# Graph convolution with a mixture-of-experts layer: six uneven routing groups, an earlier first group, and a pause of the experts beside the last routing

**Trace summary.** The page is one execution under the profiler, slowest core; times in us unless marked ns, Lnnn a source line. Parts: engine busy times, 40 slices in busy tenths (PEclk is TensorE's granted clock), DMA queues, the critical chain, the costliest instruction groups (busy, mean ns, idle before and its releaser), DMA issues.

```text
span 1700.3 us, 24698 instructions
## 1 busy us (share of the span) xinstructions
PE 1240.4 (73%) x6776; PEld 1065.8 (63%) x6776; DVE 930.8 (55%) x2945; ACT 712.6 (42%) x1890; POOL 1100.6 (65%) x1123
## 2 busy tenths in 40 slices
PE   5797776776763699987498888368988569980891
PEld 2576665665653588876377777257877458870790
DVE  7779996666662455554355555345555444532331
ACT  5640003555542556654355564335554435530220
POOL 5227777777777777756777777777777777305103
PEclk9985556788877799999699999679998879995896
DMA  9355974474473678764578784368886468632763
GB/s 324 129 149 170 362 250 129 126 242 126 131 219 119 189 237 249 240 196 132 171 240 257 239 260 140 124 201 244 258 255 184 131 198 274 214 120 86 228 225 97
DMA packets 208178, 334.39 MB, mean 197 GB/s; under 512 B 37500, under 2 KB 137667, under 8 KB 206635
## 3 DMA queue, kind: packets, MB, share of 16 engines
q1 hardware_dynamic: 147883, 183.22, 32.4%
q0 software_dynamic: 52608, 142.00, 29.5%
q10 hardware_dynamic: 7552, 7.60, 1.4%
HBM read 259.10 MB, written 79.99 MB: 199 GB/s over the span
## 4 chain that ended last, share of the span: by engine, by line
PE 30%; DVE 20%; POOL 19%; ACT 12%; issue 12%; DMA 6%; ACTq 1%; SPq 1%; DVEq 0%; POOLq 0%
POOL ring L426 11%; PE ps L770 9%; PE ps L832 8%; ACT keep L922 7%; PE ps L819 7%; POOL slot_inputs L460 5%; DVE work L1154 4%; DVE work L1150 3%; PE ps L724 3%; DMA ring<-h_rows,recs 3%; ACT L947 2%; DMA big<-in_L_ffn_W_dram 1%; DVE work L1147 1%; POOL work L474 1%; DVE S L1222 1%
## 5 line engine op out<-in xcount | busy, mean ns | idle before, releaser
L426 POOL DMA_INDIRECT ring<-h_rows,recs x792 | 772.6, 976 | 241.3 <-issue 233.7
L922 ACT ACTIVATE keep<-lockb,coef 128x128 f32<-128x128 f32 x882 | 349.9, 480 | 327.8 <-DVE coef L1215 327.8
L770 PE MATMUL ps<-ring,S 128*128 128x256 f32 x1584 | 400.2, 412 | 42.8 <-DVE S L1222 42.8
L770 PEld LDWEIGHTS ps<-ring,S 128*128 128x128 f32 x1584 | 325.0, 208 | 97.4 <-DVE S L1222 45.9
L1222 DVE SCALAR_TENSOR_TENSOR S<-iota_row,coef,keep 128x128 f32<-128x128 f32 x882 | 295.6, 352 | 86.9 <-ACT keep L922 59.1
L819 PE MATMUL ps<-work,big 128*128 128x128 f32 x2128 | 274.7, 285 | 4.2 <-DMA big<-in_L_ffn_W_dram 3.1
L832 PE MATMUL ps<-big,work 128*128 x1064 | 256.4, 384 | 24.1 <-ACT work L947 22.3
L819 PEld LDWEIGHTS ps<-work,big 128*128 128x128 f32 x2128 | 263.2, 201 | 6.4 <-DMA big<-in_L_ffn_W_dram 4.6
L832 PEld LDWEIGHTS ps<-big,work 128*128 128x128 f32 x1064 | 193.7, 192 | 50.6 <-issue 29.5
L1324 DVE TENSOR_TENSOR work<-ps,b_b 128x256 f32<-128x256 f32 x133 | 56.4, 424 | 295.8 <-PE ps L832 293.1
L947 ACT ACTIVATE work<-ps,param_cols 128x128 f32<-128x128 f32 x532 | 149.2, 370 | 154.2 <-PE ps L819 153.1
(11 more groups left out here) (208 smaller groups left out, 1160.6 us busy)
## 6 DMA issues: line engine op xcount, KB each, us to landing
big<-in_L_ffn_W_dram SPq DMA_DIRECT2D x133, 512.0 KB, 5.1
big<-slot_inputs SPq DMA_DIRECT2D x133, 128.0 KB, 4.0
slot_outputs<-work SPq DMA_DIRECT2D x133, 128.0 KB
ring<-h_rows,recs POOLq DMA_INDIRECT x792, 3.7
h_rows<-ring SPq DMA_DIRECT2D x7, 899.5 KB, 5.3
xw<-x_rows SPq DMA_DIRECT2D x49, 128.0 KB, 4.1
x_rows<-xw SPq DMA_DIRECT2D x49, 128.0 KB, 4.0
work<-x_rows SPq DMA_DIRECT2D x49, 128.0 KB, 3.0
```

The lines of the kernel that those rows point to most:

```text
L426: g.indirect_dma_start(places[q][:, u, :], None, h_dram, bass.IndirectOffsetOnAxis(ap=idx[:, half * UN + u, 0:1], axis=0)).then_inc(gather ...
L770: pe.matmul(ps[:, w % 2, 0:D], S[:, t % NS, :], places[place_of[i]][:, u, 0:D], start=(c == 0), stop=(c == COLS - 1)).then_inc(messages_up, 1)
L922: act.activation(keep[:, i % 2, u, :], lockb[:, w % NLOCKB, :], ACT.Identity, scale=coef[:, i % 2, 5, u:u + 1], bias=coef[:, i % 2, 4, u:u ...
```

**Timings so far.**

- median of 3 runs: 1699.03 us (1698.3 to 1700.09)
- the profiled execution's own time: 1702.28 us
- its span in the profile: 1700.3 us
- TensorE busy (matmuls): 1240.4 us, 73%
- VectorE busy: 930.8 us, 55%
- ScalarE busy: 712.6 us, 42%
- GpSimd busy: 1100.6 us, 65%
- granted TensorE clock, mean: 0.844
- indirect fetches of h rows, the ring's main group: 792, 976 ns each

**Computes.**

```python
# x (6250,256); src, dst, edge_weight (106250 edges, sorted by dst)
h = layernorm(x) @ W_eff.T                          # W_eff: W pruned by a threshold from the norms of the columns
msg = edge_weight[:, None] * h[src]
# messages with a norm under 0.1 of the mean norm are dropped, unless the node is locked or the edge is a loop
msg = where((norm(msg) < 0.1 * mean_norm) & ~lock, 0, msg)
x = x + segment_sum(msg, dst) + b
# mixture of experts, 8 experts, 256 -> 512 -> 256, top 2
xn = layernorm(x) * gamma + beta
logits = xn @ Wr + br
w = softmax(top2(logits))
for e in range(8):
    y += (gelu(xn @ W1[e] + b1[e]) @ W2[e] + b2[e]) * w_full[:, e]
x = x + y
```

**Patch.** There are six groups of 6, 10, 10, 9, 8 and 6 windows in place of five of 12, 11, 10, 9 and 7. By 2G + 7 for the full groups, and 21 and 19 tiles for the last ones, the expert tiles are 19 + 27 + 27 + 25 + 23 + 19 = 140 in place of 31 + 29 + 27 + 25 + 21 = 133. The 5 ring places in `big` are used for packs 0 to 11 alone and no longer up to pack 23, so that W2 and the tiles of the first group can be there from then on. Slots follow from the constants: the tiles of the first group begin at slot 23 and no longer at slot 33. The first four groups take two tiles a slot, the fifth 2.5 (12 steps in slots 92 to 96), then no step in slots 97 to 99, and its other 13 steps in slots 100 to 104; the sixth takes three a slot in slots 105 to 111. Before, the fourth group took three a slot in slots 90 to 98 and the fifth three a slot in slots 103 to 110. W1 is asked for two tiles ahead and no longer one, in the same three buffers. The queue asks for the row block of the next combination one combination earlier.

```diff
-EARLY = 24
+EARLY = 12
 SPILL = (20, 21, 22, 23)
 NS = 12
 NREC, NLOCKB, NX, NXG, NXO, NXR, NW1 = 8, 4, 4, 16, 3, 4, 3
-GROUPS = (12, 11, 10, 9, 7)
-SCATTER_LAGS = (8, 5, 5, 5, 4)
-FFN_LAG = 2
-FFN_RATES = (2, 2, 2, 3, 3)
+GROUPS = (6, 10, 10, 9, 8, 6)
+SCATTER_LAGS = (15, 5, 5, 5, 5, 4)
+BEGIN_LAGS = (12, 7, 7, 7, 7, 6)
+FFN_RATES = (2, 2, 2, 2, 2.5, 3)
+QUIET = 3
 COMBINE_LAG = 3
...
     for g in range(len(GROUPS)):
-        slot = max(slot, last_pack[g] + SCATTER_LAGS[g] + FFN_LAG)
+        slot = max(slot, last_pack[g] + BEGIN_LAGS[g])
         begin_at.append(slot)
-        left = list(range(tiles_of[g] + 2))
-        while left:
-            take = FFN_RATES[g]
-            steps[slot] = [(g, j) for j in left[:take]]
-            left = left[take:]
+        first, j = slot, 0
+        while j < tiles_of[g] + 2:
+            if PACKS - 1 <= slot < PACKS - 1 + QUIET:
+                first += 1
+            else:
+                upto = min(math.floor((slot - first + 1) * FFN_RATES[g]), tiles_of[g] + 2)
+                steps[slot] = [(g, k) for k in range(j, upto)]
+                j = upto
             slot += 1
         done_at.append(slot - 1)
...
                     for j in range(3):
                         load_rows(g, j)
                     load_w1(g, 0)
+                    load_w1(g, 1)
...
                 def load_x2(w):
+                    sp.wait_ge(x2_out[w % NX], 16 * (w // NX + 1))
                     if w >= NXO:
                         sp.wait_ge(out_out[w % NXO], 16 * (w // NXO))
...
                     for w in combine_in.get(i, ()):
-                        sp.wait_ge(x2_out[w % NX], 16 * (w // NX + 1))
-                        load_x2(w)
+                        if w == 0:
+                            load_x2(0)
+                        if w + 1 < WINDOWS:
+                            load_x2(w + 1)
                     for g, j in steps.get(i, ()):
...
-                        if j + 1 < tiles_of[g]:
-                            load_w1(g, j + 1)
+                        if j + 2 < tiles_of[g]:
+                            load_w1(g, j + 2)
```

More of the change, by code:

```diff
@@ L1 @@
+import math
 from contextlib import ExitStack
```

**Effect.** The edit saved 0.51% of the run time.

| | kernel before | changed kernel |
|---|---|---|
| median | 1700.12 us (6 runs) | 1690.99 us (6 runs) |
| ratio to before | | 0.9949, 95% interval 0.9936 to 0.9961 |
| span in the profile | 1700.3 us | 1688.8 us |

The change makes the kernel about 9 us faster, where 41 us were forecast; the time lies outside the range of 1636 to 1686 us.

A forecast was written before the change was run, and what follows sets the result against it. GpSimd's fetches were taken to set the pace up to about 1385 us, TensorE from there. The last pack's product at 1475 us plus a tail of 183 us gave 1658 us, 1636 to 1686 us in eight cases of ten.

The forecast's parts named there:

- The last fetch of h rows: GpSimd's queue before the last pack: its 65 DMAs left at 1385 us, issued back to back, would be out at 1467 us.
- The saving forecast at the late slots: Late slots carry none to 2.5 tiles, before three, so the last pack's product comes 26 us earlier.
- slots that it took to be bound by GpSimd: Where most of the 13 more steps and seven more tiles were put; fetches set the pace up to about 1385 us.
- The last pack's product: End of the last pack's product on TensorE: expected at about 1475 us, where it was 1501 us.
- Behind the last pack: Tail after the last pack's product: 17 us to the scatter, 133 us of steps, 33 us of combinations; 183 us, before 197.
- the fifth group's tiles in the wait for the last scatter: Behind the last pack, the fifth group's other 13 steps fill the wait, where TensorE's time was idle before.
- The counter-case: Smaller ring and experts from slot 23 block early, last pack stays at 1501 us, W1 binds the tail: 1721 us; slower 0.05.

**Why the prediction was wrong.**

The prediction was 1658 us, 41 us under before; measured were 1691 us, 9 us under before. It got the direction, and missed the size. Its sum was 1475 us to the end of the last pack's product and 183 us behind it. Measured in the profile were 1512 and 176 us.

**The last fetch of h rows: the step that failed.** It was taken that GpSimd, with as many DMAs as before ahead of the last pack, issues the last of them at about 1467 us once TensorE no longer holds it up late. The count was right (1123 GpSimd instructions in both), and without the change the last fetch of h rows really starts at 1462 us. But the forecast took GpSimd's position at 1385 us over from the kernel before, and the change made it stand still earlier: 47.6 us of idle time ahead of the last fetch in place of 21.7 us. The fetch starts at 1488 us. The saving forecast at the late slots was one of TensorE's time; there GpSimd is now the later of the two. With this, the forecast put the tiles that it moved and added into slots that it took to be bound by GpSimd, at no price. In the first group's slots that was not so, as the next paragraph shows. It had also read that GpSimd hardly waits for anyone; the kernel before already had one wait of 17.3 us (at 770 us) at the second group's scatter.

**The main cause of the missing gain.** The expert tiles of the first group now stand in slots 23 to 33. Two tiles and a pack cost TensorE 12.9 us a slot, GpSimd needs 11.3 us a pack. GpSimd gets ahead, comes to the scatter of the second group, and waits 33 us for a routing that TensorE is not yet up to. With 1.5 tiles a slot in the first group, a slot costs TensorE 11.0 us, the routing is done 22 us sooner and the wait is 10.5 us. The last fetch comes 27 us sooner, and the kernel takes 1663.5 us instead of 1691.0 us. So 22.5 of the 33 us are TensorE's pace in these slots, shown with all 140 tiles and the seven-place ring left as they are; that run also has the first group's combinations three slots later in GpSimd's order, behind the entry with this wait, and which of the two saved another 5 us of idle time is not separated. Of the smaller ring only one wait of 5.6 us is seen; a kernel with the larger ring, or with fewer tiles, was not run. The scatter moved three slots later by itself doesn't help: GpSimd stood 37.5 us at the first group's fetch of results instead, and the kernel took 1694.0 us. Whether moving both would have won the time as well was not run.

The 10.5 us that are left can't come from TensorE's pace in these slots, since a slot of 11.0 us is shorter than GpSimd's 11.3 us. Two things in the record would make such a wait, and no run separates them. TensorE stood still for 9.65 us before the first group's first tile, in both kernels, since its rows are scattered only until 469 us. And GpSimd passes slots 20 to 23 without fetching, as these four packs are put by ahead, so it comes into this stretch with a lead.

**The last pack's product: a term that was too small.** It was put 8 us behind GpSimd's last DMA; the measured distance, from the start of the last fetch to the end of the product, is 24 us. Together with the late fetch this is the miss of 37 us (1475 against 1512 us). It isn't a result of the late fetch: with 1.5 tiles a slot in the first group the last fetch starts at 1460.6 us, sooner than the forecast had it, and the last pack's product ends at 1485.1 us, again 24 us later. The chain of waits of the changed kernel shows the distance grow:

```profile
1407.25 3.10 DMA ring<-h_rows,recs
...
1416.54 5.66 PE ps L779 x16
...
1432.34 6.89 DMA ring<-h_rows,recs
...
1444.36 3.42 PE ps L828 x16
...
1448.26 4.00 PE ps L779 x18
```

The first of these packs has no tile step ahead of it, and its product ends 15 us after the start of its last fetch. The second has the fifth group's first tile step ahead of it, and a fetch that lands only after 6.9 us: 20 us. In the four slots from there on TensorE takes 15.0 us a slot (2.5 tiles, busy 27.6 of 30.1 us in two slots), and GpSimd 11 DMAs, 13.9 us, so the distance grows to 24 us. That is read from the trace; a lower rate for this group was not run.

**Behind the last pack.** Here the number was good, but in part by luck: 183 us were given, 176 us measured, where the kernel before takes 199 us. The scatter starts 16.6 us after the last pack (17 were given), the other tiles of the fifth group and those of the sixth take 129 us (133 given), the last combinations 31 us (33 given). But the forecast took the gain to come mainly from the fifth group's tiles in the wait for the last scatter. With all else changed and the two fetches ahead left out, the end comes 195 us after the last pack's product, only 5 us less than before. With the two fetches ahead alone, on the kernel before, it is 190 us, 9 us less. Only both together give the 23 us. In the kernel without the fetches ahead the last combinations take 41 us: the 33 us given for them hold only because of an edit that had no price in the forecast. The pause itself is worth nothing: without it the scatter starts 22 us later, the last group's first product at 1586.0 instead of 1584.3 us, and the time is 1690.4 us.

**The small edits were taken for side matters, and carry the whole gain.** Groups, ring, rates and pause without the fetches ahead gave 1709.8 us, 8.5 us slower than before (ratio 1.0044, interval 1.0031 to 1.0057). The two fetches ahead without the rest gave 1689.1 us, 12 us faster (0.9928). The two parts don't add up: 8.5 - 12 would be 3.5 us faster, and together they give 9. On top of the regrouping the fetches ahead save 19 us (1709.8 to 1691.0 us). In the profiles that is 1.0 us at the last pack, 7.7 us in the tiles behind it and 10.5 us in the last combinations. The forecast had named W1's fetch; the row block's was not priced, and it is the larger of the two there: alone it takes the kernel before from 1701.3 to 1691.8 us. The loads of row blocks stood in the chain of waits of the kernel before, between each pair of VectorE's additions:

```profile
1675.64 2.23 DMA work<-x_rows
1677.90 0.50 DVE work L1333
1678.42 0.50 DVE work L1335
1678.93 0.34 SPq L685
```

Four of the last six such loads of 128 KB land after 2.0 to 2.2 us there, the other two after 2.8 and 4.9 us. The Trainium skill, "DMA: Bandwidth & Descriptors", section "Anatomy of one DMA — SWDGE (gpsimd) path", fits a DMA issued by GpSimd with 2.0 us and the bytes over 436e3; an estimate by it for 131072 bytes is 2.3 us. These loads come from SyncE's queue, and the trace's 2.0 to 2.2 us are close to that all the same. By this estimate 2.0 of the 2.3 us do not go with the bytes; no run here tried a smaller load. Asked for sooner, the load is gone from the chain: the last windows then take GpSimd's 2.5 us each instead of about 3.7 us.

**The counter-case.** In it, fetches and tiles block each other early, by the smaller ring and the tiles that begin at slot 23, so that the last pack's product stays at 1501 us, and W1's loads bind the tail at 5 us a tile. The first half came about and worse (1512 us), though mainly by the tiles and hardly by the ring; the second didn't: in the last group 74 us go to 19 tiles, 3.9 us each.

**What to carry to other kernels.**

Where two engines run the same static order of slots, compare them slot by slot: a stretch in which the engine that doesn't limit the whole kernel was only 14% slower than the one that does (12.9 against 11.3 us) made most of a 33 us wait of the limiting one at its next entry that needs the other, and here that loss was not given back later. To see what is left of a queue's work late in the span, don't take its position from the kernel before; count its standing times from the start. A change made of one large and some small parts needs a price for each: here the regrouping cost 8.5 us, and a load asked for one window earlier won 9.5 us alone, as much as the whole change.

**What the runs showed of the hardware beyond that.**

The last window has 106 rows instead of 128, and its scatters hold GpSimd longer, not shorter: the last two take 1.56 us each, those of full windows 0.97 us. In the changed kernel:

```profile
1540.53 0.97 POOL L465 DMA_INDIRECT slot_inputs<-work,pos_i  x1 [0.30 <-issue]
1541.81 1.56 POOL L465 DMA_INDIRECT slot_inputs<-work,pos_i  x1 [0.30 <-issue]
1543.67 1.56 POOL L465 DMA_INDIRECT slot_inputs<-work,pos_i  x1 [0.30 <-issue]
```

Its fetch of results, the last DMA of GpSimd, also lands late: 6.2 us after its issue, where the median of such fetches is 3.4 us, and this stands at the very end of the chain. The cause stays open; none of the experiments changes the number of rows. On why this work sits on GpSimd at all: the Trainium skill, "GPSIMD Engine Reference", section "Key points", calls it the only option for indirect DMAs. No run here tried another engine.
